# Expert rows scattered block by block to their tokens' rows, and a second attention that starts on the first batch

## The chip, the cores and the metric

One core of one Trainium2 chip runs the whole program. The metric is the device time of one execution in microseconds (us). Times of stretches come from one profiled execution; times on a trace's clock count from the start of its span.

## The reference

Two decoder layers in post-norm form work on x of 2 batches x 512 tokens x 256 channels. Each layer is an attention, a cross attention and a feed-forward part, and after each of the six parts x becomes the layer norm of x plus the part's result. Three parts matter here: the mixture of experts that ends the first layer, the layer norm behind it, and the self attention that opens the second layer:

```python
# first layer, third part: 8 experts, 2 of them per token, and one shared expert
_, idx = jax.lax.top_k(logits + rb, K)
w = jax.nn.softmax(jnp.take_along_axis(logits, idx, axis=-1), axis=-1)
h = jnp.einsum('bsd,edh->bseh', x, W1) * jax.nn.silu(jnp.einsum('bsd,edh->bseh', x, W3))
expert_out = jnp.einsum('bseh,ehd->bsed', h, W2)
...
out = out + jnp.einsum('bsh,hd->bsd', hs, Ws2)
...
# second layer, first part: 16 heads of 16 channels, no projections
q = x * rotation_params[None, :, None, :]
k = x * entangle_params[None, :, None, :]
v = x
attn_weights = jax.nn.softmax(jnp.einsum('bhid,bhjd->bhij', q, k) * scale, axis=-1)
```

## The kernel before

The program is written by hand for five engines. Each engine has its own list of instructions and works through it in order; semaphores tie the lists together. TensorE is PE, VectorE DVE, ScalarE ACT, GpSimd POOL; SyncE (SP) only issues DMAs. The 1024 tokens are 8 tiles of 128 rows, tiles 0 to 3 being batch 0 and 4 to 7 batch 1.

**Experts.** The routing on DVE gives every pair of token and chosen expert (16 x 128 pairs) a row in a buffer of 23 blocks x 128 rows, `xs_scr`. POOL scatters the tokens' rows there with 16 indirect DMAs (L1632). The block loop then runs 23 times: SP loads a block (L1863), PE transposes it (`turn_rows`), multiplies by the gate and up weights (`gate_or_up`), transposes the hidden rows (`turn_hidden`) and multiplies by the down weights (`down_block`); ACT and DVE do what lies between, DVE's `block_out` (L1217) copies the result from PSUM to one of two buffers `ys`, and SP stores it to `ys_scr` (L1868). When all blocks are stored, POOL gathers the two rows of each token with 16 indirect DMAs (L1641), and DVE adds them, weighted (`combine`, L1242). The shared expert's last product, `shared_out`, is 8 groups of 4 x 2 matmuls at the end of the block loop; DVE adds each to x (`add_bank`, L864).

**Layer norm and second attention.** DVE's `row_stats` and `half_moments` make mean and variance, ACT the root (`roots`, L1345), DVE's `half_normalised` (L845) the new rows, four tiles at a time. POOL reorders each tile's channels (L1647), PE transposes it, ACT copies it to `xT`. DVE's `split` (L816, L818, L825) and POOL's `third` (L1588) cut a scaled piece of `xT` into three bf16 parts; there are 8 pieces of 128 x 512, for keys and queries of 2 halves of channels of 2 batches. SP copies the parts into stacks, one group of 8 heads after the other (`stage_keys`, `stage_queries`, L1711). The attention works in 8 quads of 4 heads. For each quad PE first makes the scores with queries as rows (`row_piece`, L530), DVE takes each row's maximum (`maxima`, L1008), and SP carries the maxima to the query stack through DRAM (`max_rows`, L1738 and L1741); then PE makes the scores again, transposed and less the maximum (`score_piece`, L542), ACT takes the exponential (L1407) and PE multiplies by the values (L553). PE's list puts 28 row pieces, two to each `maxima` instruction, ahead of the first score piece:

```python
for r in range(steps + LEAD):          # 16 + 12
    row_piece(r)
for quad in range(QUADS):
    pe.wait_ge(sm[f"negm_in{quad % 2}"], 48 * (quad // 2 + 1))
```

Before the change all 8 splits lie ahead of the first `maxima` on DVE, and SP issues all 48 stack copies and the 2 MB load of the next part's context (L1888) ahead of the first maxima.

Of the kernel before, what the change touches and what calls it, by code (L numbers as in the profile page):

```python
# [17 lines left out]
F32 = mybir.dt.float32  # L18
# [50 lines left out]
YG_RING = 8  # L69
# [25 lines left out]
def decoder(nc, a, out):  # L95
    with ExitStack() as ctx:
# [38 lines left out]
        block_at = sb("block_at", [1, BLOCKS], U32)  # L135
        rbias = sb("rbias", [P, E])
# [65 lines left out]
        ys = [pool4[:, 1024 + i * D:1024 + (i + 1) * D] for i in range(2)]  # L202
        yg = [values[:, i * D:(i + 1) * D] for i in range(YG_RING)]
        positions = idx8[:, 0:2 * TT]
        wmat_ring = [wmat[:, i * 512:(i + 1) * 512] for i in range(4)]
# [26 lines left out]
        ys_scr = nc.dram_tensor("ys_scr", [BLOCKS * P, D], F32, kind="Internal").ap()  # L232
# [16 lines left out]
        ys_stored = [sem(f"ys_stored{i}") for i in range(2)]  # L249
        yg_in = [sem(f"yg_in{i}") for i in range(YG_RING)]  # L250
# [29 lines left out]
        VALUE_TILES = (0, TT, TT + B)  # L280
# [6 lines left out]
        V_EARLY = 6  # L287
        mark = {}
# [8 lines left out]
        def _(pe):  # L297
# [205 lines left out]
            def attention(i, keys):  # L503
# [54 lines left out]
                pe.wait_ge(act_free, ar.n)  # L558
                for r in range(steps + LEAD):
                    row_piece(r)  # L560
# [61 lines left out]

# [32 lines left out]

            turn_rows(0)
# [14 lines left out]
            pe.wait_ge(shared_down_in, 16)  # L671
            pe.wait_ge(dve_free, mark["shared_dve"][-1])
            shared_out(0)
            turn_hidden(BLOCKS - 1)
            shared_out(1)
            down_block(BLOCKS - 1, offsets[BLOCKS - 1])
            for t in range(2, TT):
                shared_out(t)

# [17 lines left out]
            for t in range(TT):  # L697
                pe.wait_ge(x_by_dim, t + 1)
                transpose_tile(lambda c: xd[:, t * D + c * P:t * D + (c + 1) * P])
            pe.wait_ge(act_free, ar.n)  # L700
            mark["xT3"] = ar.n
            attention(1, T)
# [14 lines left out]
            pe.wait_ge(ctx_in, 32)  # L717
# [64 lines left out]
        def _(dve):  # L782
# [214 lines left out]
            def attention(i, keys, ln):  # L997
# [38 lines left out]
                maxima(0)  # L1036
                maxima(1)
# [176 lines left out]
            def block_out(j):  # L1214

                wait(dve, ys_stored[j % 2], 16 * (j // 2))
                emptied(dve.tensor_copy(ys[j % 2], bank()[:, 0:D]))  # L1217

            dve.wait_ge(raw_in, 16 * 2)
# [8 lines left out]
            dve.wait_ge(scattered, 16 * 2 * TT)  # L1228
            add_bank(0)
            add_bank(1)  # L1230
            block_out(BLOCKS - 1)
            for t in range(2, 5):
                add_bank(t)

            def combine(t):

                if t + 5 < TT:
                    add_bank(t + 5)
                for k in range(2):
                    n = 2 * t + k  # L1240
                    dve.wait_ge(yg_in[n % YG_RING], 16 * (n // YG_RING + 1))
                    dve.scalar_tensor_tensor(xt_(t), yg[n % YG_RING], chosen_weights[:, k * TT + t:k * TT + t + 1],  # L1242
                                             xt_(t), ALU.mult, ALU.add).then_inc(combined, 1)
                    dve.wait_ge(combined, n + 1)

            layernorm_start(combine)
            layernorm_end(2, combine, ahead=0)


            step(dve.tensor_scalar(rot_scaled[:, :], rotent[:, 0:DC], QK_SCALE, None, ALU.mult))  # L1250
            sync()
            dve.wait_ge(act_free, mark["xT3"])
            for b in range(B):
                for c in range(DC):
                    cols = slice(c * N + b * T, c * N + (b + 1) * T)
                    split(xT[:, cols], [kparts(j, N)[:, cols] for j in range(3)], rotent[:, DC + c:DC + c + 1], kparts_ready,
                          wmat_ring)
                    split(xT[:, cols], [p[:, cols] for p in qparts], rot_scaled[:, c:c + 1], qparts_ready, wmat_ring)
            attention(1, T, 3)
# [67 lines left out]
        def _(act):  # L1327
# [58 lines left out]
            def attention(i, keys):  # L1386
# [10 lines left out]
                for quad in range(QUADS):  # L1397
                    for m in range(steps):
# [5 lines left out]
                        act.wait_ge(sm["score_full"], n + 1)  # L1404
# [576 lines left out]
```

## Time and profile before

| | us |
|---|---|
| median of 3 runs (lowest, highest) | 1065.94 (1065.51, 1069.66) |
| profiled execution, its own time | 1066.52 |
| its span | 1064.7 |
| busy in the span: PE, DVE, ACT, POOL | 897.7, 703.7, 432.9, 138.9 |
| block loop, first transpose to last `block_out` | 441.7 to 583.4 |
| last `block_out` to the first score piece of the second attention | 583.4 to 661.3 |

The busy times are sums over stages that have different limits: PE is busy through the block loop and through the attentions, and much less between the two. What the change is worth is read from that part.

### The profile page before, as it was taken

Reading aid. Unit: us, or ns where it says so; the run is one execution under the profiler, and the core shown is the slowest. Engines: PE = TensorE matmul, PEld = TensorE weight load, DVE = VectorE, ACT = ScalarE, POOL = GpSimd, SP = SyncE. Lnnn points to the kernel's source line nnn. Section 1 sums busy time; section 2 is a strip of 40 time slices with the busy share of each in tenths; the row PEclk is TensorE's granted clock in tenths of the full one; section 3 lists DMA queues with packets and bytes.
Section 4 is the critical chain, followed back from the end, with each engine's and each line's share of the span. In section 5 each row is a group of like instructions: output and inputs, shape, how many; then the busy total and the mean of one; then the engine's idle time right before and its main releaser. Section 6 shows DMA issues by size and latency. Waiting matters only on the chain. (4 is left out here: it accounts for less than half of the span.)

```text
span 1064.7 us, 12023 instructions
## 1 busy us (share of the span) xinstructions
PE 897.7 (84%) x4054; PEld 407.6 (38%) x4054; DVE 703.7 (66%) x1154; ACT 432.9 (41%) x832; POOL 138.9 (13%) x170
## 2 busy tenths in 40 slices
PE   6988898999999879799999524999686799965995
PEld 2565552222222245366667400222232122233663
DVE  4677787788888254136732695887466788659675
ACT  0200411588888933122221311777512177742122
POOL 2200230000000012300000750000123000012111
PEclk9986996799999988899999855999788599998898
DMA  8770268000023373211110265011121001110001
GB/s 279 203 239 10 48 156 161 8 3 8 23 73 110 98 283 139 74 40 50 41 49 30 80 145 176 9 26 26 55 76 49 9 10 25 25 35 1 1 1 40
DMA packets 73718, 77.52 MB, mean 73 GB/s; under 512 B 23239, under 2 KB 59529, under 8 KB 73001
## 3 DMA queue, kind: packets, MB, share of 16 engines
q1 hardware_dynamic: 71868, 72.45, 23.7%
q0 software_dynamic: 1792, 4.33, 1.3%
q8 instruction: 33, 0.54, 0.2%
q14 instruction: 25, 0.20, 0.1%
HBM read 40.08 MB, written 10.17 MB: 47 GB/s over the span
## 5 line engine op out<-in xcount | busy, mean ns | idle before, releaser
L1008 DVE TENSOR_REDUCE negmax<-row_banks 128x1 f32<-128x1024 f32 (+1 forms) x256 | 301.2, 1217 | 74.7 <-PE row_banks L530 74.7
L530 PE MATMUL row_banks<-arena 100*128 100x512 bf16 (+1 forms) x512 | 211.6, 434 | 47.6 <-DMA arena<-parts 24.2
L542 PE MATMUL act_bank<-arena 99*128 99x512 bf16 x512 | 193.5, 392 | 18.8 <-DMA arena<-max_scr 12.9
L530 PEld LDWEIGHTS row_banks<-arena 100*128 100x128 bf16 (+1 forms) x512 | 48.0, 102 | 219.1 <-DVE negmax L1008 155.4
L316 PE MATMUL row_banks<-arena,parts 128*128 (+1 forms) x324 | 92.3, 425 | 0.5 <-ACT parts L1362 0.5
L1407 ACT ACTIVATE pool<-act_bank,maskbias 128x512 f32<-128x512 f32 x128 | 81.3, 687 | 15.4 <-PE act_bank L542 15.0
L542 PEld LDWEIGHTS act_bank<-arena 99*128 99x128 bf16 x512 | 49.1, 99 | 100.2 <-ACT pool L1407 29.5
L1407 ACT ACTIVATE xT<-act_bank,maskbias 128x512 f32<-128x512 f32 x128 | 80.7, 690 | 10.7 <-PE act_bank L542 10.2
L1407 ACT ACTIVATE pool<-act_bank 128x512 f32<-128x512 f32 x128 | 70.3, 598 | 27.5 <-PE act_bank L542 27.2
L1407 ACT ACTIVATE xT<-act_bank 128x512 f32<-128x512 f32 x128 | 70.2, 606 | 17.7 <-PE act_bank L542 17.6
L553 PE MATMUL out_bank<-pool,arena 128*32 128x512 f32 x512 | 70.2, 621 | 0.4
L553 PE MATMUL out_bank<-xT,arena 128*32 128x512 f32 x512 | 68.2, 605 | 2.1 <-ACT xT L1407 2.1
L316 PEld LDWEIGHTS row_banks<-arena,parts 128*128 128x128 f32 x324 | 54.8, 191 | 16.7 <-issue 12.5
L864 DVE TENSOR_TENSOR x<-row_banks,x 128x256 f32<-128x256 f32 x48 | 20.0, 417 | 58.0 <-PE row_banks L316 41.4
L1212 DVE TENSOR_TENSOR pool<-row_banks,pool 128x512 f32<-128x512 f32 x23 | 15.9, 692 | 63.2 <-PE row_banks L316 63.2
L316 PE MATMUL row_banks<-xT,wmat 128*128 128x512 f32 x96 | 45.5, 634 | 10.1 <-DMA wmat<-in_ret_qk 8.7
L1543 POOL COPY arena<-arena 128x256 f32<-128x256 f32 (+1 forms) x24 | 11.7, 496 | 271.6 <-PE out_bank L553 266.8
L316 PE MATMUL act_bank<-arena,parts 128*128 x92 | 45.2, 615 | 1.1 <-ACT parts L1433 1.1
L1407 ACT ACT_TABLE_LOAD x3 | 3.8, 1283 | 97.4 <-PE act_bank L542 97.4
L1438 ACT ACTIVATE pool<-act_bank 128x512 f32<-128x512 f32 x23 | 13.7, 597 | 70.7 <-PE act_bank L316 70.7
L1588 POOL TENSOR_TENSOR parts<-pool,parts 128x512 bf16<-128x512 f32 (+1 forms) x22 | 25.7, 1170 | 98.2 <-DVE parts L825 98.2
L1369 ACT COPY arena<-act_bank 128x256 f32<-128x256 f32 x16 | 6.0, 372 | 79.3 <-PE act_bank L316 79.3
(218 smaller groups left out, 1218.9 us busy)
## 6 DMA issues: line engine op xcount, KB each, us to landing
arena<-parts SPq DMA_DIRECT2D x144, 128.0 KB, 2.4
arena<-in_w SPq DMA_DIRECT2D x26, 512.0 KB, 6.2
arena<-parts SPq DMA_DIRECT2D x24, 256.0 KB, 7.7
arena<-wmat SPq DMA_DIRECT2D x28, 128.0 KB
xs_scr<-in_zeros SPq DMA_DIRECT2D x1, 2944.0 KB, 12.6
parts<-xs_scr SPq DMA_DIRECT2D x23, 128.0 KB, 2.1
ys_scr<-pool SPq DMA_DIRECT2D x23, 128.0 KB, 1.7
arena<-in_table SPq DMA_DIRECT2D x4, 512.0 KB, 7.5
```

The lines of the kernel that those rows point to most:

```text
L316: last = pe.matmul(dst, l, r, start=(i == 0), stop=(i == len(pairs) - 1))
L530: last = pe.matmul(row_double[double % 2][:, half * 512:(half + 1) * 512], qstack[0:row_rows, u * T + t * P:u * T + (t + 1) * P], kstack[0 ...
L542: pe.matmul(act_bank[n % NS][:, :], kstack[0:KROWS - 1, keys_at(u, k * P, P)], qstack[0:KROWS - 1, u * T:(u + 1) * T], start=True, stop=Tr ...
L553: last = pe.matmul(out_bank[h * VW:(h + 1) * VW, :], quad_values[quad % 2][:, at:at + VW], weights[(quad * steps + k * QH + h) % 8], start ...
L864: emptied(dve.tensor_tensor(xt_(t), bank()[:, 0:D], xt_(t), ALU.add))
L1008: dve.tensor_reduce(negmax[:, d * columns:(d + 1) * columns], row_double[n % 2].rearrange("p (c n) -> p c n", c=columns), X_AXIS, ALU.max, ...
L1212: emptied(dve.tensor_tensor(hs[j % 2], bank()[:, :], hs[j % 2], ALU.mult))
L1369: act.copy(v0[:, b * H:(b + 1) * H, k, 0:HD], full[:, 0:D].rearrange("p (h d) -> p h d", h=H))
L1407: act.activation(weights[n % 8], act_bank[n % NS][:, :], ACT.Exp, bias=maskbias[:, at:at + 1] if i == 0 else 0.0).then_inc(sm["probs_ready ...
L1438: emptied(act.activation(hs[j % 2], bank()[:, :], ACT.Silu))
L1543: pool.tensor_copy(quad_values[quad % 2].rearrange("p (x two) -> p x two", two=2)[:, 0:each, 0], values[:, quad * each:(quad + 1) * each]) ...
L1588: pool.tensor_tensor(p[2][0:n, cols], ring[thirds[0] % len(ring)][0:n, :], p[1][0:n, cols], ALU.subtract).then_inc(ready, 1)
```

## The change

Five things are changed together.

1. While the block loop starts, POOL scatters each pair's number (`pair_ids`, one word) to the pair's row of a small table in DRAM, `target_scr`, with 16 more indirect DMAs. SP loads the table in two DMAs of single words (`targets`, 128 x 4 and 128 x 19).
2. In the block loop SP stores no more. POOL scatters each finished block with one indirect DMA to `y_scr`, row by row to the place of its pair; `ys` has four buffers. After the last block SP loads both rows of a tile with one plain DMA of 256 KB, 8 in all; the 16 gathers are gone.
3. The shared expert's groups 0 to 3 run ahead of the block loop, and groups 4 to 7 stay at its end.
4. The layer norm, the transposes, the splits and the values go batch by batch. DVE does batch 0's four splits ahead of the last three tiles of batch 1, and batch 1's four splits between the maxima of quad 0 and quad 1. ACT issues the query stack's copies for the first group of heads; batch 1's stacks follow the first and the second `max_rows` on SP.
5. The context is loaded in 4 pieces of 512 KB during quads 4 to 7.

```diff
+            pool.wait_ge(ids_in, 16 * 2)
             for n in range(2 * TT):
...
                 pool.indirect_dma_start(
-                    yg[n % YG_RING], None, ys_scr[:, :],
-                    bass.IndirectOffsetOnAxis(ap=positions[:, k * TT + t:k * TT + t + 1], axis=0)
-                ).then_inc(yg_in[n % YG_RING], 16)
+                    target_scr[:, :], bass.IndirectOffsetOnAxis(ap=positions[:, n:n + 1], axis=0),
+                    pair_ids[:, n:n + 1], None).then_inc(ids_scattered, 16)
+            for j in range(BLOCKS):
+                if j in (0, YS_RING):
+                    pool.wait_ge(targets_in[j // YS_RING], 16)
+                pool.wait_ge(dve_free, mark["blocks"]["down"][j])
+                pool.indirect_dma_start(
+                    y_scr[:, :], bass.IndirectOffsetOnAxis(ap=targets[:, j:j + 1], axis=0),
+                    ys[j % YS_RING], None).then_inc(ys_stored[j % YS_RING], 16)
...
-            for j in range(BLOCKS):
-                if j + XS_RING < BLOCKS:
-                    load_rows(j + XS_RING)
-                store_rows(j)
-
-            sp.wait_ge(kparts_ready, 12 + 1)
+            for j in range(BLOCKS - XS_RING):
+                load_rows(j + XS_RING)
+                if j == 1:
+                    sp.wait_ge(ids_scattered, 16 * 2 * TT)
+                    for part in range(2):
+                        of_blocks = slice(0, YS_RING) if part == 0 else slice(YS_RING, BLOCKS)
+                        sp.dma_start(targets[:, of_blocks],
+                                     target_scr.rearrange("(j p) o -> p (j o)", p=P)[:, of_blocks],
+                                     allow_slow_non_contiguous=True).then_inc(targets_in[part], 16)
+            for i in range(YS_RING):
+                sp.wait_ge(ys_stored[i], 16 * len(range(i, BLOCKS, YS_RING)))
+            y_pairs = y_scr[0:2 * N, :].rearrange("(k t p) d -> t p k d", k=2, p=P)
+            for t in range(TT):
+                sp.dma_start(upper[:, 2 * t * D:2 * (t + 1) * D].rearrange("p (k d) -> p k d", k=2),
+                             y_pairs[t]).then_inc(yg_in[t], 16)
...
+            pe.wait_ge(shared_down_in, 16)
+            pe.wait_ge(dve_free, mark["shared_dve"][TJ - 1])
+            for t in range(TJ):
+                shared_out(t)
             turn_rows(0)
...
             layernorm_start(combine)
-            layernorm_end(2, combine, ahead=0)
...
+            half_normalised(2, 0)
+            row_stats(TJ, combine)
+            split_half(0)
+            for t in range(TJ + 1, TT):
+                row_stats(t, combine)
+            half_moments(1)
+            half_normalised(2, 1)
+            attention(1, T, 3, lambda: split_half(1))
...
                 maxima(0)
+                second_half()
                 maxima(1)
...
                 for r in range(steps + LEAD):
+                    if r == 4:
+                        second_half()
+                        pe.wait_ge(act_free, ar.n)
                     row_piece(r)
...
                 max_rows(0)
+                late_stacks(0)
                 max_rows(1)
+                late_stacks(1)
```

On DVE, between the last `block_out` and the second quad's maxima, the order was this (rows that repeat are left out; `rotent` marks a key's split, `rot_scaled` a query's, `negmax` the maxima):

```order
L842 RECIPROCAL rstd<-sd 128x4 [waits ln_sd]
L845 TENSOR_SCALAR x<-x,meanvar,rstd 128x256 [waits dve_step]
L1242 SCALAR_TENSOR_TENSOR x<-arena,chosen_weights,x 128x256 [waits yg_in6]
L845 TENSOR_SCALAR x<-x,meanvar,rstd 128x256 x3
L816 TENSOR_SCALAR parts<-xT,rotent 128x512 [waits kparts_ready,act_free,dve_step]
L818 SCALAR_TENSOR_TENSOR wmat<-xT,rotent,parts 128x512 [waits dve_step]
L825 CAST parts<-wmat 128x512 [waits dve_step]
L816 TENSOR_SCALAR parts<-xT,rot_scaled 128x512 [waits qparts_ready]
L1008 TENSOR_REDUCE negmax<-row_banks 128x2 [waits row_full1] x8
L1015 STREAM_TRANSPOSE negmax_t<-negmax 128x32 [waits row_free1]
```

and is now:

```order
L855 RECIPROCAL rstd<-sd 128x4 [waits ln_sd]
L1256 SCALAR_TENSOR_TENSOR x<-arena,chosen_weights,x 128x256 [waits yg_in4]
L829 TENSOR_SCALAR parts<-xT,rotent 128x512 [waits kparts_ready,act_free]
L829 TENSOR_SCALAR parts<-xT,rot_scaled 128x512 [waits kparts_ready]
L1256 SCALAR_TENSOR_TENSOR x<-arena,chosen_weights,x 128x256 [waits yg_in7]
L858 TENSOR_SCALAR x<-x,meanvar,rstd 128x256 x3
L1021 TENSOR_REDUCE negmax<-row_banks 128x2 [waits row_full1] x8
L1036 TENSOR_TENSOR negparts<-negres,negparts 128x32 [waits dve_step]
L829 TENSOR_SCALAR parts<-xT,rotent 128x512 [waits kparts_ready,act_free]
L829 TENSOR_SCALAR parts<-xT,rot_scaled 128x512 [waits qparts_ready]
L1021 TENSOR_REDUCE negmax<-row_banks 128x2 [waits row_full1] x8
```

Four splits now lie between the tiles of batch 1, and four between the maxima of quad 0 and those of quad 1.

On PE, at the door of the second attention, the order was this (L331 transposes a tile, L530 is a row piece):

```order
L331 MATMUL act_bank<-cst,arena 128x128 [waits act_free,x_by_dim]
L331 MATMUL act_bank<-cst,arena 128x128
L530 MATMUL row_banks<-arena 128x512 [waits q_staged0,k_staged0,act_free,rows_loaded0,dve_free]
L530 MATMUL row_banks<-arena 128x512 x3
L530 MATMUL row_banks<-arena 128x512 [waits row_free1]
```

and is now:

```order
L536 MATMUL row_banks<-arena 128x512 [waits k_staged0,rows_loaded0,q_staged0,dve_free]
L536 MATMUL row_banks<-arena 128x512 x3
L337 MATMUL act_bank<-cst,arena 128x128 [waits act_free,x_by_dim]
L337 MATMUL act_bank<-cst,arena 128x128
L536 MATMUL row_banks<-arena 128x512 [waits row_free1,act_free]
L536 MATMUL row_banks<-arena 128x512
L536 MATMUL row_banks<-arena 128x512 [waits row_free1]
```

Four row pieces come ahead of batch 1's transposes; the other 24 still stand ahead of the first score piece.

## Rows read from the trace of the kernel before

**Rows 1.** Stretches: us; busy PE, PEld, DVE, ACT, POOL; PE clock, DMA share, GB/s.
```profile
435.20:441.70 6.50, 0.18 (x2) 0.03 (x1) 0.69 (x1) 0.00 (x0) 2.33 (x3) 0.84 0.32 108
...
631.40:661.30 29.90, 14.27 (x28) 1.96 (x28) 19.60 (x22) 0.00 (x0) 3.18 (x4) 0.50 0.71 209
661.30:758.80 97.50, 91.29 (x489) 25.40 (x490) 66.11 (x92) 73.01 (x138) 6.19 (x9) 0.96 0.09 23
```

**Rows 2.** Timeline (start, us, engine, line, operation), end of the block loop.
```profile
582.67 10.52 PE L316 MATMUL row_banks<-parts,arena 128*128 128x256 f32 x48
582.97 0.43 DVE L1217 COPY pool<-row_banks 128x256 f32<-128x256 f32 x1 [1.33 <-PE row_banks L316]
...
593.03 0.60 PE L331 MATMUL act_bank<-cst,parts 128*128 128x128 f32 x4
...
600.41 0.27 ACT L1459 COPY arena<-act_bank 64x128 f32<-64x128 f32 x1
...
600.70 1.28 ACT L1345 ACT_TABLE_LOAD   x1
...
602.54 1.40 DVE L845 TENSOR_SCALAR x<-x,meanvar,rstd 128x256 f32<-128x256 f32 x4
```

**Rows 3.** The same view, second half of the layer norm.
```profile
603.86 1.01 DVE L1242 SCALAR_TENSOR_TENSOR x<-arena,chosen_weights,x 128x256 f32<-128x256 f32 x2
...
608.44 0.99 DVE L1242 SCALAR_TENSOR_TENSOR x<-arena,chosen_weights,x 128x256 f32<-128x256 f32 x2
...
609.93 0.38 DVE L837 BATCH_NORM_AGGREGATE meanvar<-stats 128x2 f32<-128x6 f32 x4
...
610.88 1.99 DVE L845 TENSOR_SCALAR x<-x,meanvar,rstd 128x256 f32<-128x256 f32 x4
611.36 2.55 POOL L1647 COPY arena<-x 128x256 f32<-128x256 f32 x4 [2.83 <-DVE x L845]
```

**Rows 4.** Timeline, the first three splits on DVE.
```profile
615.18 0.49 DVE L816 TENSOR_SCALAR parts<-xT,rotent 128x512 bf16<-128x512 f32 x1 [1.80 <-issue]
...
616.83 0.48 DVE L816 TENSOR_SCALAR parts<-xT,rot_scaled 128x512 bf16<-128x512 f32 x1
...
619.24 0.48 DVE L816 TENSOR_SCALAR parts<-xT,rotent 128x512 bf16<-128x512 f32 x1
```

**Rows 5.** Timeline, the start of the second attention.
```profile
633.72 9.41 DVE L1008 TENSOR_REDUCE negmax<-row_banks 128x2 f32<-128x1024 f32 x8
...
644.18 7.06 DVE L1008 TENSOR_REDUCE negmax<-row_banks 128x2 f32<-128x1024 f32 x6
...
650.69 0.48 SPq L1738 DMA_DIRECT2D max_scr<-negparts  x1
658.03 1.88 SPq L1741 DMA_DIRECT2D arena<-max_scr  x3
...
661.31 0.61 PE L542 MATMUL act_bank<-arena 99*128 99x512 bf16 x1 [11.34 <-DMA arena<-max_scr]
```

**Rows 6.** DMA issues by line: KB each, median us from issue to landing.
```profile
mkv_scr<-arena SPq DMA_DIRECT2D x2, 128.0 KB, 2.4
...
wmat<-in_x_Wq SPq DMA_DIRECT2D x1, 256.0 KB, 2.9
```

**Rows 7.** One line's instructions: ns min/median/max, first and last start.
```profile
L1641 POOL DMA_INDIRECT arena<-ys_scr,idx x16: 942/946/1201, 585.4 to 604.4; - x16
```

**Rows 8.** DMA queue: packets, MB, share of 16 engines' span.
```profile
q1 hardware_dynamic: 71868, 72.45, 23.7%
```

**Rows 9.** Timeline, the start of the block loop and its sixth block.
```profile
439.61 3.11 SPq L1863 DMA_DIRECT2D parts<-xs_scr  x4
...
442.92 3.73 PE L316 MATMUL act_bank<-arena,parts 128*128 x4 [0.55 <-ACT parts L1433]
...
455.05 1.88 PE L316 MATMUL act_bank<-arena,parts 128*128 x4
...
470.56 0.38 PE L331 MATMUL act_bank<-cst,parts 128*128 128x128 f32 x2
```

More of the change, by code:

```diff
@@ L248, in decoder @@
         xs_in = [sem(f"xs_in{i}") for i in range(XS_RING)]
-        ys_stored = [sem(f"ys_stored{i}") for i in range(2)]
-        yg_in = [sem(f"yg_in{i}") for i in range(YG_RING)]
+        ys_stored = [sem(f"ys_stored{i}") for i in range(YS_RING)]
+        ids_in, ids_scattered, targets_in = sem("ids_in"), sem("ids_scattered"), [sem(f"targets_in{i}") for i in range(2)]
+        yg_in = [sem(f"yg_in{t}") for t in range(TT)]
         combined = sem("combined")
@@ L696, in _, with transpose_by_dim @@
             mark["weights_used"] = ar.n
[L697 to L702, printed above, removed]
+            def transpose_by_dim(half):
+                for t in range(half * TJ, (half + 1) * TJ):
+                    pe.wait_ge(x_by_dim, t + 1)
+                    transpose_tile(lambda c: xd[:, t * D + c * P:t * D + (c + 1) * P])
+                mark["xT3", half] = ar.n
+            transpose_by_dim(0)
+            attention(1, T, lambda: transpose_by_dim(1))
             for t in range(TT):
@@ L1214, in block_out @@
             def block_out(j):
-                wait(dve, ys_stored[j % 2], 16 * (j // 2))
-                emptied(dve.tensor_copy(ys[j % 2], bank()[:, 0:D]))
+                wait(dve, ys_stored[j % YS_RING], 16 * (j // YS_RING))
+                emptied(dve.tensor_copy(ys[j % YS_RING], bank()[:, 0:D]))
+            dve.wait_ge(scattered, 16 * 2 * TT)
+            for t in range(TJ):
+                add_bank(t)
             dve.wait_ge(raw_in, 16 * 2)
@@ L1404, in attention @@
                         act.wait_ge(sm["score_full"], n + 1)
+                        if n == 4 and first_weights_free is not None:
+                            act.wait_ge(rest_ready, first_weights_free)
                         k, h = divmod(m, QH)
@@ L1533, in preset, with attention @@
                 pool.wait_ge(ones_ready, 2 * presets[0])
-            def attention(i, keys, between=lambda: None):
+            def attention(i, keys, second_half=lambda: None):
                 sm, pieces = att_sems[i], keys // P
@@ L1567, in attention @@
                 normalise(2, 1)
-                between()
                 normalise(3, 4)
@@ L1649, in _, with half_by_dim, thirds_of_half @@
+            def half_by_dim(half):
+                for t in range(half * TJ, (half + 1) * TJ):
+                    pool.wait_ge(x_ready, 2 * TT + t + 1)
+                    pool.tensor_copy(xd[:, t * D:(t + 1) * D].rearrange("p (c d h) -> p c d h", c=DC, d=HD),
+                                     xt_(t).rearrange("p (c h d) -> p c d h", c=DC, d=HD)).then_inc(x_by_dim, 1)
+            half_by_dim(0)
             preset()
-            for b in range(B):
+            def thirds_of_half(b):
                 for c in range(DC):
@@ L1652, in _ @@
                     cols = slice(c * N + b * T, c * N + (b + 1) * T)
-                    third([kparts(j, N) for j in range(3)], cols, kparts_ready, wmat_ring)
-                    third(qparts, cols, qparts_ready, wmat_ring)
-            pool.wait_ge(values_ready, VALUE_TILES[1])
-            attention(1, T)
+                    third([kparts(j, N) for j in range(3)], cols, kparts_ready, late_rests)
+                    third(qparts, cols, qparts_ready, late_rests)
+            thirds_of_half(0)
@@ L1657, in _ @@
+            half_by_dim(1)
+            attention(1, T, lambda: thirds_of_half(1))
             for b in range(B):
```

134 lines of the change are left out of this document (75 added, 59 removed).

## The prediction

> **What bounds the kernel now.** I read the stretches first, then the timeline from the end of the block loop to the second attention, then the DMA rows. In the attention's steady part PE is busy for 91.3 of 97.5 us, at a granted clock of 0.96 of full speed: work for PE itself bounds it [rows 1]. Just ahead of that, from 631.4 to 661.3, PE is busy for 14.3 of 29.9 us and was granted 0.50, which is the lower of its two levels, 1.2 GHz. So the time that can be won lies between the last block's result, at 583.0 [rows 2], and the first score piece, at 661.31 [rows 5]. The reader is to see there one engine after the other holding the end:
>
> - PE works off six shared groups, 48 matmuls in 10.52 us [rows 2], that is 1.75 a group; DVE's adds go at that pace.
> - ACT's copies for the weights end at 600.7, and only then come its table load and the root; DVE's first normalisation starts at 602.54 [rows 2].
> - POOL reorders batch 1 from 611.36, and DVE's first split starts 3.8 later, at 615.18 [rows 3, 4].
> - Eight splits, then 14 maxima from 633.72 to 651.2 [rows 4, 5].
> - SP first sends the maxima at 650.69, although those of quad 0 were ready at 644.2, because all stacks and the context load stand ahead of it; the store then takes until 658.03 [rows 5].
>
> Behind 661.31 the change leaves PE's work as it is, so the sum asks one thing: when does the first score piece start? I work on the clock of the profiled execution: 1066.52 us, span 1064.7, 0.58 above the median of the runs.
>
> **Start of the block loop.** Four shared groups (4 x 1.75 = 7.0) move into a stretch of 6.5 us in which PE is busy for 0.18 [rows 1]. They cost some 0.6 at its end. But PE then enters the first block without a pause: the first gate product took 3.73 after the pause and takes 1.88 later [rows 9]. Net -1.2.
>
> **The detour of the pair numbers.** SP may load the table when the 16 new scatters have landed. SP goes on at 439.61 [rows 9], when the last scatter of tokens has landed; with a landing of 2.4, as of the store in [rows 6], that one was issued at 437.2. An indirect DMA takes POOL (604.4 - 585.4) / 15 = 1.27 [rows 7], so the new ones end with an issue at 437.2 + 16 x 1.27 = 457.5 and land at 459.9. SP then issues the two table loads, some 1.2, and the rows of the sixth block at 461.1, which stand behind them in SP's list. With 2.4 for a load they are there at 463.5; PE wants them at 470.56 - 1.2 = 469.4 [rows 9]. So 5.9 us are in hand for the time that the table occupies the queue. It is 2944 separate words, 184 for each of 16 DMA engines. Lower bound: the store of 1024 pieces landed in 2.4, as fast as large ones [rows 6], and nothing is lost. Upper bound: each word costs what a packet costs on the mean, 0.237 x 16 x 1064.7 / 71868 = 56 ns [rows 8], so 10.3 us, and PE stalls 4.4. I take +1.0, nearer to the store, whose row is the nearest in kind. Start and detour together: -0.2. The scatters of the blocks (23 x 1.27 in a loop of 140 us) and four buffers hide beside PE; SP's stores leave a queue that waits for nothing else.
>
> **From the last block to the first normalisation.** The last `down_block` follows one shared group instead of two, so `block_out` ends at 583.4 - 1.75 = 581.65. Its scatter lands 2.5 later, and the plain load of 256 KB takes 2.9 [rows 6]: 587.1. DVE is free of adds at about 586.9, since PE's groups end four groups (7.0) earlier. Four tiles at (608.44 - 603.86) / 3 = 1.53 [rows 3] and the moments, 0.4: 593.7. Later tiles' loads come faster than DVE takes them, some 1.3 apart at the 209 GB/s of another busy stretch [rows 1]. ACT ends its copies at 600.7 - 7.0 = 593.7, then the table load 1.28 (now with a small activation, 0.3) and 0.56 to DVE's normalisation [rows 2]: it starts at 595.85, 6.7 earlier than before. DVE idles some 2 us for ACT.
>
> **Batch 0's splits.** POOL starts 0.5 after DVE and the first split 3.8 after that, as before [rows 3, 4]: 600.2; the normalisation (2.0) and tile 4 fit in between. A split takes 1.65 when first and 2.41 after [rows 4]: 1.65 + 3 x 2.41 = 8.9, to 609.1. Meanwhile SP copies key parts and ACT issues six query copies. I price ACT's issues as SP's, 0.6, so the stacks are in place near 610.5; at twice that, 614, still ahead of need.
>
> **Batch 1's tiles and quad 0's maxima.** Three tiles 4.6, moments to normalisation 0.95, normalisation 2.0 [rows 3]: 616.65. Two maxima find their row pieces ready. The next need batch 1's transposes: POOL from 615.15, plus 3.8 = 618.95, plus two matmuls at 0.45. That leaves a gap of 0.8. Eight maxima take 9.41 [rows 5] and the small steps behind them 1.05: 627.9.
>
> **Batch 1's splits and the door.** Another 8.9: 636.8. PE's list holds 28 row pieces ahead of the first score; two banks are filled in advance, so the last double piece waits until four of quad 1's maxima are done, 4 x 1.18 = 4.7: 641.5, and the pieces 0.9 and a start: 642.5. The maxima of quad 0 are sent at 627.9 and land long before. What is late next is thus DVE, no longer SP.
>
> **Sum.** 661.31 - 642.5 = 18.8, and 0.2 from the loop: 19.0 less. 1066.52 - 19.0 = 1047.5; less the 0.58, I forecast **1047.0**.
>
> **A rule against the change.** All 16 gathers that ran on POOL beside DVE's adds and sums took 942 to 1201 ns, median 946 [rows 7], so DVE cost one of them 0.26 at most. The Trainium skill's page SBUF — State Buffer (section SBUF: two separate sides) says that a DMA issued by GpSimd gets its descriptors written through a port that DVE can hold for a whole instruction, and advises SP or ACT instead; the change goes the other way with 23 stores. The page puts such a DMA at about 620 ns alone and 3100 beside a copy; by that the sum would be some 2.5 later, an estimate from that page. By the row it stays as it is.
>
> **Rivals.**
>
> - *The table is slow, at 56 ns a word or a little more.* For: no row has single words. Against: the store of 1024 pieces. The sum with 4.4 to 5.5 instead of 1.0: 1050.4 to 1051.5.
> - *The same queue, far slower: slower than before.* SP's list puts block 5's rows behind the table. The point of decision is 5.9 + 1.0 + 19.0 = 25.9 us for the table, 141 ns a word. At 180 ns the table takes 33.1, PE stalls 27.2, and the time is 1047.0 - 1.0 + 27.2 = 1073.2. Between this and the case above lies a stall of 14.6 to 25.3, which ends within half a per cent of today's time. Against both: they need 2 to 3 times the mean of packets that are mostly larger.
> - *POOL's issue is held up by DVE at the end.* Only the last scatter is on the path. One held instruction costs 0.3 [rows 7], and 0.4 to 0.8 more if DVE then also misses its tiles: 1047.3 to 1048.1. This is the skill's rule in this kernel's rows. It is within the forecast's spread, but a mechanism of its own.
> - *The gain is partly given back in the attention.* Twelve late stack copies stand on SP between the second and third `max_rows`, and four context pieces in quads 4 to 7. A store of maxima behind a large load took 7.3 [rows 5]. If each of these five places costs 1.0 to 1.5: 1052 to 1054.5. Against: the copies need some 8 us, and by the old spacing there are about 11.
> - *The first batch enters at once, or not at all.* If scores could start when quad 0's maxima land, 627.9 plus two trips of 2.4, the time would be 1037.2. PE's list, with 28 pieces first, speaks against. If on the other hand SP or ACT staged too late for the early maxima, the second half would catch up and the gain be some 10: 1056.
>
> **How the numbers follow.** Chances: forecast 0.60, slow table 0.11, the stall in between 0.03, far slower 0.04, POOL held up 0.08, given back 0.08, at once 0.03, not at all 0.03. The forecast's own spread is about 3 either way: POOL's reorder and ACT's issues by 1, the tiles by 1, the table by 1. The range 1043.5 to 1053.5 takes in that spread, the slow table, POOL and most of the give-back, some 0.83 in all. Half a per cent, about what a measurement of this kernel can tell from no change, is 5.3 us. Above 1071.3 lies only the far slower table, 0.04; from 1060.6 to 1071.3 the stall in between, 0.03; all others are below. Faster 0.93, same 0.03, slower 0.04.
>
> **What would show it.** In the new profile: PE busy in the hole ahead of block 0 and a first gate product near 1.9; block 5's transpose without a long wait on DMA; the first normalisation 6 to 7 us earlier; four splits, eight maxima, four splits on DVE with no long hole; the first score piece released by DVE's maxima and not by the DMA of maxima, some 18 to 20 us earlier; quads as long as before. It is wrong if PE waits for `xs_scr` in block 5 by more than 5 us, if the first score waits for DMA, or if quads 2 to 7 grow.

## The result and the profile after

The changed kernel takes **1056.85 us** (median of 5 runs, 1054.43 to 1058.42) against 1066.05 of the kernel before in the same job; the ratio is 0.990, interval 0.9882 to 0.9917. It is faster, by 9.2 us, half of the 19 us forecast, and 3.35 above the upper end of the forecast's range. The profiled execution took 1055.86, its span is 1054.0; that is 10.66 less than the profiled one of before.

The timeline of the changed kernel at the start of the block loop (PE and SP), beside [rows 9]:

```profile
435.20 7.07 PE L322 MATMUL row_banks<-parts,arena 128*128 128x256 f32 x32
439.64 14.94 SPq L1917 DMA_DIRECT2D parts<-xs_scr  x5
446.46 0.69 PE L337 MATMUL act_bank<-cst,parts 128*128 128x128 f32 x2 [4.19 <-DMA parts<-xs_scr]
447.70 3.77 PE L322 MATMUL act_bank<-arena,parts 128*128 x4 [0.55 <-ACT parts L1453]
```

The four shared groups fill the hole as meant, from 435.20 to 442.27, and SP issues the first rows at 439.64, as before (439.61). But the rows are late: PE waits for them until 446.46, 4.19 us. The first gate product, forecast at 1.9, takes 3.77, and starts 4.78 later than before. The second takes 2.74 instead of 1.88, so at its end block 0 is 5.65 later. The DMA issues from 434 to 472 (line, KB each, median us from issue to landing) show what shared the DMA engines with those rows. First the row loads of the kernel before, then the changed kernel:

```profile
parts<-xs_scr SPq DMA_DIRECT2D x7, 128.0 KB, 2.0
```

```profile
parts<-xs_scr SPq DMA_DIRECT2D x8, 128.0 KB, 6.2
target_scr<-pair_ids,idx POOLq DMA_INDIRECT x16, 5.8
xs_scr<-x,idx POOLq DMA_INDIRECT x4, 2.4
...
targets<-target_scr SPq DMA_DIRECT2D x1, 2.0 KB, 3.4
targets<-target_scr SPq DMA_DIRECT2D x1, 9.5 KB, 4.0
```

A load of a block's rows lands after 6.2 instead of 2.0; POOL's scatters of pair numbers, 128 words or 512 bytes in all each, land after 5.8, where its scatters of whole token rows land after 2.4. The stretches of the changed kernel (us; busy PE, PEld, DVE, ACT, POOL; PE clock, DMA share, GB/s) say the same of the engines:

```profile
437.00:442.00 5.00, 5.00 (x25) 4.30 (x23) 1.27 (x3) 0.00 (x0) 3.88 (x4) 1.00 0.33 90
442.00:452.00 10.00, 5.25 (x9) 2.12 (x8) 0.42 (x1) 0.80 (x2) 7.56 (x9) 0.71 0.37 34
452.00:470.00 18.00, 17.45 (x62) 9.89 (x61) 2.92 (x5) 4.51 (x10) 7.03 (x8) 0.97 0.30 38
```

From 442 to 452 the DMA engines are busy for 37% and move 34 GB/s; in the 5 us before, 33% moved 90 GB/s. They are as busy as before and move little more than a third as much. From the end of the loop on (timeline, DVE, ACT, SP and PE), beside [rows 2 to 5]:

```profile
586.89 0.42 DVE L1231 COPY pool<-row_banks 128x256 f32<-128x256 f32 x1 [1.40 <-PE row_banks L322]
590.15 3.96 SPq L1935 DMA_DIRECT2D arena<-y_scr  x8
593.07 1.01 DVE L1256 SCALAR_TENSOR_TENSOR x<-arena,chosen_weights,x 128x256 f32<-128x256 f32 x2 [0.61 <-DMA arena<-y_scr]
599.43 1.28 ACT L1487 ACT_TABLE_LOAD   x1
601.37 1.98 DVE L858 TENSOR_SCALAR x<-x,meanvar,rstd 128x256 f32<-128x256 f32 x4
605.76 0.49 DVE L829 TENSOR_SCALAR parts<-xT,rotent 128x512 bf16<-128x512 f32 x1 [0.44 <-ACT xT L1357]
625.93 7.06 DVE L1021 TENSOR_REDUCE negmax<-row_banks 128x2 f32<-128x1024 f32 x6 [1.08 <-PE row_banks L536]
634.16 0.37 SPq L1790 DMA_DIRECT2D max_scr<-negparts  x1
644.20 2.17 PE L536 MATMUL row_banks<-arena 96*128 96x512 bf16 x4 [10.11 <-DVE negmax L1021]
648.51 0.63 PE L548 MATMUL act_bank<-arena 99*128 99x512 bf16 x1
```

Here each step comes as forecast, only later. Beside the forecast's times, each less the 0.2 that its sum takes off for the loop, the last `block_out` ends 5.9 late (587.31), the first normalisation comes 5.7 late, the first split 5.8, the send of quad 0's maxima 6.5, the first score piece 6.2 (648.51 for 642.3). It waits for nothing of its own any more: PE's row pieces ahead of it wait for DVE's maxima. In the kernel before it waited 11.34 for a DMA [rows 5]. Two more us went behind the door:

```profile
648.50:657.80 9.30, 9.30 (x27) 2.54 (x26) 6.26 (x11) 4.78 (x8) 0.00 (x0) 0.50 0.02 3
657.80:668.60 10.80, 10.80 (x63) 3.21 (x62) 8.96 (x13) 8.26 (x16) 0.42 (x1) 1.00 0.56 149
```

In this view of stretches PE runs at the lower level, 1.2 GHz, for 9.3 us behind its first score piece; before, it was granted 0.52 over the 7.3 us behind 661.31. The account of the profiled gain: 12.80 at the first score piece (661.31 to 648.51), less 1.15 in the attention (its end, SP's load of the next `x_Wq`, comes 11.65 earlier), less 0.95 in the rest, which takes 306.2 instead of 305.3 from that load to the end of the span.

### The profile page after: what moved, and what is told of

Same layout as the page of the kernel before. It is cut to its first block and busy times, and to the rows that moved or that the text cites. A ratio compares the mean times of both kernels' runs of the same rounds, so it can differ in the third digit from the quotient of the medians.

```text
span 1054.0 us, 12038 instructions
## 1 busy us (share of the span) xinstructions
PE 898.8 (85%) x4054; PEld 407.8 (39%) x4054; DVE 703.5 (67%) x1154; ACT 433.9 (41%) x833; POOL 162.0 (15%) x193
## 5 line engine op out<-in xcount | busy, mean ns | idle before, releaser
L1021 DVE TENSOR_REDUCE negmax<-row_banks 128x1 f32<-128x1024 f32 (+1 forms) x256 | 301.0, 1216 | 66.3 <-PE row_banks L536 66.2
L1685 POOL DMA_INDIRECT y_scr<-pool,targets x23 | 23.2, 1009 | 106.7 <-DVE pool L1231 98.8
```

Source lines behind the costliest of these rows:

```text
L1021: dve.tensor_reduce(negmax[:, d * columns:(d + 1) * columns], row_double[n % 2].rearrange("p (c n) -> p c n", c=columns), X_AXIS, ALU.max, ...
L1685: pool.indirect_dma_start(y_scr[:, :], bass.IndirectOffsetOnAxis(ap=targets[:, j:j + 1], axis=0), ys[j % YS_RING], None).then_inc(ys_store ...
```

## The experiments

**1 to 4: what makes the first rows late, and what the shared groups are worth.**

The pair numbers later, still correct in their place:

```diff
+            for i in range(XS_RING):
+                pool.wait_ge(xs_in[i], 16)
             for n in range(2 * TT):
                 pool.indirect_dma_start(
                     target_scr[:, :], ...
...
-                if j == 1:
+                if j == 3:
                     sp.wait_ge(ids_scattered, 16 * 2 * TT)
```

> POOL waits until the rows of blocks 0 to 2 have landed before it issues the 16 scatters of pair numbers; the target loads move two blocks later on SP. Theory A (the single words in flight slow the first row loads): block 0's transpose starts near 442 as before, not 446.5, the first gate product takes about 1.9 instead of 3.8, and the time falls by 5 to 6.5, to about 1050.5. Theory B (any indirect scatter in flight slows the loads): the same here, since all 16 come later. Theory C (the start is late for another reason, the five loads at once or PE's clock): no change, 1056 to 1057.

Measured: 1046.33 (6 runs, 1045.09 to 1047.80), ratio to before 0.979, interval 0.9761 to 0.982. Timeline on PE, the start and the first score piece:

```profile
435.68 7.07 PE L322 MATMUL row_banks<-parts,arena 128*128 128x256 f32 x32
442.59 0.38 PE L337 MATMUL act_bank<-cst,parts 128*128 128x128 f32 x2
443.52 1.98 PE L322 MATMUL act_bank<-arena,parts 128*128 x4 [0.55 <-ACT parts L1453]
...
641.74 0.63 PE L548 MATMUL act_bank<-arena 99*128 99x512 bf16 x1
```

PE enters block 0 without a wait, and the first score piece comes at 641.74, 0.6 from the forecast's 642.3. Theory A and B hold, C falls. The gain on the changed kernel is 10.5, more than the 5 to 6.5 expected. Of the 9.4 between the two profiles, 6.8 lie at the first score piece, 2.1 in the attention (97.15 instead of 99.26) and 0.5 behind it. The 2.1 go with the clock, as PE is at the lower level for 3.0 us behind the first score piece instead of 9.3. They do not come with late rows as such: in the profile of 15, whose rows are as late as the changed kernel's, the attention takes 97.58, and 4.6 are lost behind it instead. Stretches with late scatters:

```profile
641.70:644.70 3.00, 3.00 (x8) 0.92 (x7) 2.52 (x3) 1.79 (x3) 0.00 (x0) 0.50 0.00 0
644.70:659.60 14.90, 14.38 (x81) 4.26 (x80) 12.66 (x21) 10.96 (x22) 0.42 (x1) 1.00 0.36 94
```

The scatters left out:

```diff
-            for n in range(2 * TT):
-                pool.indirect_dma_start(
-                    target_scr[:, :], ...
...
-        "spare_rows": (2 * N + np.arange(BLOCKS * P, ...
+        "spare_rows": np.arange(BLOCKS * P, ...
```

> The 16 scatters of pair numbers are left out; the target table is then the rows in order, so the expert results land in the wrong rows, with the same bytes and the same number of instructions. A: the first row loads land in about 2.1, block 0 starts near 442, time about 1050.5, as with the scatters issued late. C: 1056 to 1057. If the table costs more elsewhere (a stall in a later block that the late scatters still have), this is lower than the version with late scatters by that much; expected difference 0 to 1.

Measured: 1045.72 (4 runs). That is 0.6 less than with late scatters, within the spread of the runs.

Rows of 512 bytes at the early place:

```diff
-                    target_scr[:, :], bass.IndirectOffsetOnAxis(ap=positions[:, n:n + 1], axis=0),
-                    pair_ids[:, n:n + 1], None).then_inc(ids_scattered, 16)
+                    wide_scr[:, :], bass.IndirectOffsetOnAxis(ap=positions[:, n:n + 1], axis=0),
+                    ident, None).then_inc(ids_scattered, 16)
```

> The 16 scatters carry rows of 128 words (512 bytes, of a constant) into a scratch tensor of their own instead of single words; the target table is the rows in order, so the expert results land in the wrong rows. A (it is the single word that is dear, not the number of rows): the row loads land in 2 to 3.5, block 0 starts by 443, time 1050.5 to 1052. B (the count of rows scattered decides, or POOL's queue itself): the loads land as late as with words, near 6.8, and the time is 1056 to 1058.

Measured: 1045.49 (4 runs). Wide rows, 128 times the bytes, cost nothing; rival B falls. DMA issues:

```profile
parts<-xs_scr SPq DMA_DIRECT2D x9, 128.0 KB, 2.2
wide_scr<-cst,idx POOLq DMA_INDIRECT x16, 2.2
```

The shared groups back, on the version with late scatters:

```diff
-            for t in range(TJ):
-                shared_out(t)
             turn_rows(0)
...
-            shared_out(TJ)
+            shared_out(0)
             down_block(BLOCKS - 1, offsets[BLOCKS - 1])
-            for t in range(TJ + 1, TT):
+            for t in range(1, TT):
```

> On the version with late scatters, all eight shared groups and their additions go back behind the block loop, as before the change (one group ahead of the last block's product, seven behind it). By the prediction's sum: the start of block 0 costs 1.2 more (first gate product near 3.7), and the first normalisation of the last layer norm of this layer comes 6.7 later, so the time is 7 to 8 above the version with late scatters, about 1058. Rival (the loads of the expert results and ACT's root hold the end anyway, so the groups are hidden): 0 to 2 above.

Measured: 1060.57 (5 runs, 1057.94 to 1060.96), 14.2 more than with late scatters; the mechanism holds, the size was off. In the profiles block 0's second product comes 3.24 later (1.65 of it because SP issues the first rows at 441.77 instead of 440.12, which the groups don't explain), and the first normalisation moves from 594.58 to 604.73, so 6.9 more behind the loop where 6.7 were expected. The first score piece is 10.15 later. The last 4.0 lie behind the attention, with the same work there: 309.7 instead of 305.7 from `x_Wq` on. The granted clock differs there. These are the 50 us from 190 behind `x_Wq`, one line each from the changed kernel, the one with late scatters, and this one:

```profile
937.80:987.80 50.00, 34.55 (x104) 22.17 (x104) 39.28 (x74) 8.27 (x20) 8.64 (x9) 0.76 0.00 0
```

```profile
928.90:978.90 50.00, 33.94 (x104) 21.72 (x104) 39.50 (x73) 8.80 (x22) 8.64 (x9) 0.80 0.00 0
```

```profile
939.40:989.40 50.00, 34.73 (x94) 22.12 (x95) 39.08 (x73) 7.48 (x18) 8.65 (x9) 0.69 0.00 0
```

**5 to 7: which part of the change moves the door.** All on the version with late scatters.

All tiles and splits first, as before:

```diff
-            split_half(0)
-            for t in range(TJ + 1, TT):
-                row_stats(t, combine)
...
+            layernorm_end(2, combine, ahead=0)
+            split_half(0)
+            split_half(1)
+            attention(1, T, 3)
```

> On the version with late scatters (1046.3), the order of before among the engines: all eight tiles, all eight splits, then the maxima; the lists of SP and the moved groups stay as after the change. Theory (DVE is serial, and PE's list holds 28 row pieces ahead of the first score, which wants both batches' splits and 12 maxima in either order): the first score piece comes 0 to 2 later than 641.7, time 1046 to 1048.5. Rival (the first batch's early entry is what the change is worth): about 10 more, 1056.

Measured: 1046.07 (6 runs, four of 1045.18 to 1046.36 and two of 1050.9). The first score piece comes 57.7 after SP's load of the expert results (582.17 to 639.86), against 58.4 with the first batch early (583.35 to 641.74). The early entry, by itself, is worth nothing: PE's list holds 28 row pieces either way, and DVE must do the same work for them.

SP's list as before, on top of that:

```diff
+            for b in range(B):
+                stacks_of_group(DC + b)
+            sp.dma_start(sbk(ctxT1), chunked(a["ctxT_dim"])).then_inc(ctx_in, 16)
+            collect(1)
-            collect(1, context_part, lambda b: stacks_of_group(DC + b))
```

> On the version before this one (splits first), SP's list as before the change as well: all stacks and the whole context load stand ahead of the first send of maxima. Theory (SP was the late one before): maxima of quad 0 are ready near 637, SP comes free near 640 and its store lands behind the context load near 648, first score piece near 650.5, so 8 to 10 slower than splits first, about 1055. Rival (DVE holds the door anyway): within 2 of it.

Measured: 1057.34 (4 runs), 11.3 more than the version before it. Timeline, SP and PE:

```profile
636.70 0.61 SPq L1967 DMA_DIRECT2D arena<-in_ctxT_dim  x1
637.36 0.49 SPq L1790 DMA_DIRECT2D max_scr<-negparts  x1
645.30 1.89 SPq L1793 DMA_DIRECT2D arena<-max_scr  x3
...
648.76 0.61 PE L548 MATMUL act_bank<-arena 99*128 99x512 bf16 x1 [8.42 <-DMA arena<-max_scr]
```

The maxima's store, issued behind the context load, takes 7.9 until the next step, where 5 takes 1.5 (634.38 to 635.89), and PE waits 8.42 for it, as it waited 11.34 before the change. The spans of the two profiles differ by 13.0: 8.6 at the door (66.3 from the load of the results to the first score piece, instead of 57.7), 4.0 behind the attention (310.2 instead of 306.2 from `x_Wq` on), and 0.4 elsewhere.

DVE's second splits behind two quads of maxima:

```diff
                 maxima(0)
-                second_half()
                 maxima(1)
+                second_half()
```

> On the version with late scatters, DVE does the maxima of quads 0 and 1 ahead of the second batch's splits, and SP stages the second batch behind the maxima of quad 1; two of ScalarE's weight buffers lie elsewhere, so that it need not wait for those splits. Theory (the door waits for DVE's list alone): the first score piece comes some 9 earlier, near 632; then PE waits 5 to 7 for the splits in the third quad; time 2 to 5 less, 1041 to 1044.5. Rival (DVE has no slack later, its work is only moved): 1046 to 1047.

Measured: 1050.19 (6 runs, 1048.51 to 1051.80): slower by 3.9, so neither expectation. The door does open earlier: the first score piece comes at 634.73 instead of 641.74, with the load of the results 1.9 later, so by 8.9. But in the third quad PE waits for the splits, and its clock falls once more:

```profile
645.00:650.00 5.00, 0.00 (x0) 0.00 (x0) 4.86 (x7) 0.00 (x0) 2.82 (x3) 0.69 0.69 185
650.00:654.00 4.00, 3.18 (x12) 0.64 (x12) 3.12 (x3) 1.19 (x2) 0.86 (x1) 0.50 0.75 202
654.00:658.00 4.00, 4.00 (x16) 1.19 (x16) 1.72 (x2) 1.91 (x4) 0.00 (x0) 0.61 0.69 184
```

A wait of 8.51 in one piece, at 650.82, costs that and a second stretch at 0.50.

**8: PE kept busy ahead of the door.** On the changed kernel:

```diff
+                    if i == 1 and r == 20:
+                        for n in range(26):
+                            pe.matmul(act_bank[n % NS][:, :], qstack[0:row_rows, 0:P],
+                                      kstack[0:row_rows, 0:512], start=True, stop=True)
                     row_piece(r)
```

> On the changed kernel itself, 26 matmuls whose results nobody reads stand on PE in its wait of 10.1 us ahead of quad 1's row pieces (from 634 to 644). Theory (after the first score, PE runs 9.3 us at the lower clock in the changed kernel, against 3.0 with late scatters, and that is what the second quad gives back): the clock is up by the first score piece or within 3 us of it, the third send of maxima comes 2 to 4 earlier behind the first score, and the time is 2 to 3.5 less than 1056.9, about 1054. Rival (the second quad waits for DVE whatever the clock): within 1 of 1056.9.

Measured: 1058.3 (6 runs, 1055.13 to 1059.26). It did not do what it was meant to: the clock rose during the extra matmuls and fell again in the 3 us of waiting behind them. Stretches:

```profile
640.00:643.00 3.00, 2.24 (x11) 0.79 (x9) 2.93 (x4) 0.00 (x0) 1.88 (x2) 1.00 0.76 206
643.00:646.00 3.00, 0.83 (x2) 0.13 (x2) 2.96 (x4) 0.00 (x0) 1.15 (x1) 0.82 0.75 200
646.00:649.00 3.00, 2.62 (x6) 0.40 (x6) 3.00 (x4) 0.00 (x0) 0.00 (x0) 0.50 0.38 108
```

The third send of maxima came 18.5 behind the first score piece instead of 20.2, so 1.7 of the 2 to 4 expected, and the rest behind the attention took 310.6 instead of 306.2. The extra matmuls need not be the cause of the 1.7: in the profile of 15, which has none, that send comes 18.4 behind. Whether a steadily busy PE would give back the 2 us stays open.

**9 and 10: parts of the change alone.** The scatter and the plain loads, without the moved groups, the order by batches and SP's shorter list (pair numbers late, the edits of 4, 5 and 6 together). ACT still issues six of the stack copies, so SP has 42 instead of 48:

> Of the whole change only the scatter of the expert results and the plain loads are left, with the pair numbers late: shared groups behind the block loop, splits first, SP's old list. Theory (each holder of the end hides the others: DVE's adds of eight groups hold the first normalisation as long as the gathers did, and SP's list holds the first score): 1064 to 1067, within 4 of the kernel before. Rival (the gathers alone cost 6 or more): below 1060.

Measured: 1065.44 (10 runs, 1062.1 to 1067.88), ratio 0.9954, interval 0.9934 to 0.9975. The time is as expected, one of its causes is not. The first normalisation does stay late, at 602.20 (602.54 before), but DVE has its moments at 599.3 and waits for ACT, whose table load and root stand behind the copies that follow PE's eight groups:

```profile
600.27 1.28 ACT L1480 ACT_TABLE_LOAD   x1
...
601.98 0.18 DVE L854 RECIPROCAL rstd<-sd 128x4 f32<-128x4 f32 x1 [2.68 <-ACT sd L1356]
```

Batch 1's normalisation comes at 611.24 (610.88 before), so up to there the scatter and the loads have won nothing. The first score piece is 4.5 earlier (656.80 for 661.31); that comes behind it, where the first split starts 2.0 earlier and SP, with 42 copies, sends the first maxima 4.8 earlier (645.85 for 650.69).

Only the groups, on the kernel before:

```diff
+            for t in range(TJ):
+                shared_out(t)
             turn_rows(0)
...
-                if t + 5 < TT:
-                    add_bank(t + 5)
```

> On the kernel before, only the shared groups and additions of the first four tiles move ahead of the block loop; gathers, order and SP's list stay. Theory: the start of block 0 gains about 1.2, and behind the loop the 16 gathers on POOL, 20 us long, still hold the first normalisation within 2 of before, with SP's list behind it: gain 1 to 3, 1063 to 1067. Rival (the groups alone held the end): gain of 6 or more.

Measured: 1063.14 (4 runs), ratio 0.9939, interval 0.9915 to 0.9962: its median is 5.7 below that of the kernel before in the same job (1068.80), where 1 to 3 were expected; between the two profiles it is 2.9. The gathers did not hold the first normalisation near 602: it comes at 596.00, 6.5 earlier than before. But they hold batch 1, for which DVE waits between the tiles:

```profile
601.82 0.93 DVE L1242 SCALAR_TENSOR_TENSOR x<-arena,chosen_weights,x 128x256 f32<-128x256 f32 x1 [0.89 <-DMA arena<-ys_scr,idx]
```

Its normalisation comes at 606.98 (610.88 before), so 3.9 of the 6.5 are left. From the first split to the send of the maxima, behind all stacks and the context load, it takes 35.5 as before: they are sent at 646.80, and the first score piece, at 657.82, is 3.5 earlier and waits 11.76 for that DMA.

**11, 13 to 15: what makes the words dear.** In place of the pair numbers, at the early place, pieces of other sizes and spacings, with the table in order as in 3. Rows of 64 and of 16 words take `ident[:, 0:64]` and `ident[:, 0:16]` in the diff of 3; single words `ident[:, 0:1]`, once into a column of their own, once with places multiplied by 64.

> On the changed kernel with its scatters at their early place, rows of 64 words (256 bytes, of a constant) instead of single words; target table is the rows in order, so the expert results land in the wrong rows. If the cost comes with any row below 512 bytes (then it is as dear as a word): landing near 5.8, block 0's transpose near 446.5, time 1055 to 1058. If only very small pieces are dear: landing 2 to 3, block 0 near 442.5, time 1045 to 1047.

> On the changed kernel with its scatters at their early place, rows of 16 words (64 bytes, of a constant), side by side in memory, instead of single words; target table is the rows in order, so the expert results land in the wrong rows. If what is dear is words that share a small piece of memory: landing 2 to 3, block 0's transpose near 442.5, time 1045 to 1047. If it is any piece below 256 bytes: landing 4 to 6, block 0 near 446, time 1053 to 1058.

> The same with single words (of a constant), each 256 bytes from the next in memory (its place is the pair's place times 64). If the size of the piece is what is dear: landing near 5.8, block 0 near 446.5, time 1055 to 1058, as with words side by side. If it is that they lie side by side: landing 2 to 3, block 0 near 442.5, time 1045 to 1047.

> On the changed kernel with its scatters at their early place: single words (of a constant), side by side, into a scratch tensor of their own; target table is the rows in order, so the expert results land in the wrong rows. If words side by side are dear: landing near 5.8, block 0's transpose near 446.5, time 1055 to 1058, as in the changed kernel. If it was the target table's own tensor: landing 2 to 3, time 1045 to 1047.

The kernel before took 1065.74 to 1068.80 (medians) in the jobs of these runs, 1066.05 in that of the changed kernel.

| 16 scatters of 128 pieces | time, us (runs) | rows of a block land after |
|---|---|---|
| none (2) | 1045.72 (4) | 2.1 |
| 512 bytes (3) | 1045.49 (4) | 2.2 |
| 256 bytes (11) | 1046.16 (4) | 2.2 |
| 64 bytes (13) | 1046.69 (4) | 2.1 |
| single words, 256 bytes apart (14) | 1046.89 (4) | 2.1 |
| single words, side by side (15) | 1057.21 (4) | 6.4 |
| the changed kernel | 1056.85 (5) | 6.2 |

The DMA issues of 14 and of 15:

```profile
parts<-xs_scr SPq DMA_DIRECT2D x9, 128.0 KB, 2.1
wide_scr<-cst,pair_ids POOLq DMA_INDIRECT x16, 2.1
```

```profile
parts<-xs_scr SPq DMA_DIRECT2D x8, 128.0 KB, 6.4
wide_scr<-cst,idx POOLq DMA_INDIRECT x16, 6.0
```

The same number of words, by the same instructions, from the same engine: 2.1 apart, 6.0 side by side. Neither the size of a piece nor their count is dear by itself, but single words written next to each other in DRAM; and the loads that run beside them land as late as they do. What the memory does there these runs don't show.

**12: the context in one piece.** On the version with late scatters, one load ahead of the first send of maxima as in the kernel before, and the four pieces gone:

```diff
+            sp.wait_ge(combined, 2 * TT)
+            sp.dma_start(sbk(ctxT1), chunked(a["ctxT_dim"])).then_inc(ctx_in, 16)
+            collect(1, late_stacks=lambda b: stacks_of_group(DC + b))
-            collect(1, context_part, lambda b: stacks_of_group(DC + b))
```

> On the version with late scatters (1046.3), the context is loaded in one piece again, ahead of the first send of maxima, instead of four pieces in the later quads. Theory (SP issues it near 615, and it has landed before quad 0's maxima are ready at 627.4; the four pieces cost nothing where they are): within 1.5 of 1046.3. Rival (the load delays the stacks of the second group or the store of maxima): 3 to 7 more.

Measured: 1045.82 (4 runs). SP issues it at 614.43 and sends quad 0's maxima at 627.10, as without it (627.38). The four pieces are no gain and no loss here. In this run the load is 12.7 ahead of the send, and the next step follows 1.5 behind it. In 6 the 36 stack copies put SP's send 3.0 later than in 5 and the load right ahead of it, and the next step came 7.9 behind.

## Why the forecast was right in direction and wrong in size

- **Start of the block loop, net -1.2: this step failed.** It measured +4.8 at the first gate product and +5.65 at the end of the second. The shared groups did what was said; what the step left out is what the added scatters do to the loads beside them. The pair numbers were given a landing of 2.4 and priced as a delay for whoever waits for the table. They landed after 5.8, and their cost fell on the first rows of the loop, which wait for nothing of theirs but share the DMA engines. With the scatters out of the way the step holds: block 0's second product comes 5.2 behind SP's first load (440.12 to 445.34) instead of 6.9 (439.61 to 446.48), 1.65 earlier. The prediction's sign of being wrong, a long wait for `xs_scr`, was looked for in block 5; it came in block 0.
- **The detour, +1.0 (0 to 4.4):** the table itself cost nothing. Its loads landed after 3.4 and 4.0, and PE is busy for all of 470 to 520. The lower bound was taken from a store of 1024 pieces [rows 6], and the right question, whether pieces lie side by side, was not asked.
- **A rule on small pieces.** The Trainium skill (DMA: Bandwidth & Descriptors, section Specifications) says that below 512 bytes a DMA engine does a read-modify-write. If that alone set the price, runs 11, 13 and 14 would have cost what the words cost, some 1056; they took 1046 to 1047. Words side by side did cost it. The same page of the Trainium skill (section Issuing engines are not separate DMA queues) says that DMAs of all issuers interleave on the same 16 engines; the trace agrees, with SP's rows at 6.2 while POOL's words were in flight.
- **Last block to first normalisation, splits, tiles, maxima, door:** right in order, and in size to within 0.5 for each. From the first normalisation to the first score piece the forecast has 46.65 (595.85 to 642.5); it took 47.14. DVE waits 2.09 for ACT's root, where 2 were forecast.
- **POOL held up by DVE** did not happen: the scatters of the blocks take 972 ns at the median, 1187 at most, and the loads that wait for the last one are issued 2.6 behind it.
- **What the sum left out behind the door:** 1.15 in the attention and 0.95 behind it, both at a lower granted clock for the same work (0.95 instead of 0.96, 0.86 instead of 0.87). With the 6.2 at the first score piece the profile is 8.3 above the sum. The rest of the 9.8 is the two profiled executions, 0.58 above the median before and 0.99 below it now. The rival with that name blamed the late stacks and the context pieces; the later quads are as long as before (12.1 to 12.2), and one whole load in place of the pieces changes nothing.
- **The order by batches** was read as one cause with SP's shorter list. It is not: all splits first takes the same time (5), and SP's old list costs 11.3 (6), 8.6 of it at the door. The rival "not at all" had the measured number, 1056, for another cause: no late staging held the early maxima, which wait for 1.08 in all. The gain is that of parts that hide one another. At the first score piece, in one profile each, the groups alone give 3.5 (10), run 9 gives 4.5, both together 12.6 (6), and SP's shorter list another 8.9 (5). Of the 20 us of the version with late scatters the changed kernel has about half. SP's list alone was not tried.

## The better version

The pair numbers issued once the first three blocks have landed: 1046.33, 0.979 of the kernel before, against 0.990 of the changed one, with intervals that do not touch. On top of it, all splits first (1046.07) or the context in one piece (1045.82) do as well, and are simpler; the two together were not tried.

## What to carry to other kernels

A DMA that nobody waits for still has a price: look at who else has a transfer in flight just then, and at what the neighbours wait for. Small indices or flags that are scattered into a dense column should be spread out, widened to 64 bytes, or issued where no load is urgent; of these only the last was run with the table read back from it. And before a chain is shortened at several places, ask of each whether it holds the end by itself; here the two runs with parts of the change showed 3.5 and 4.5 us at the first score piece, of the 21.5 that run 5 shows there.

## What the hardware showed that was not expected

- 16 scatters of 128 single words, side by side in DRAM, land after 6.0 and raise a neighbour's 128 KB load from 2.1 to 6.4; with 256 bytes between the words both take 2.1.
- PE's granted clock changes the time of identical work. The rest behind the second attention took 305.3 to 306.2 in 13 of the 17 profiles, at a mean clock of 0.86 to 0.87, and 309.7 to 310.6 in the other four (4, 6, 8 and 15), at 0.84 to 0.85. What decides between the two is not shown: 15 and the changed kernel, whose first rows are equally late, fall on either side, and the runs of one and the same kernel (5) lie up to 5.8 apart. So 4 us of a difference can come from far behind the edit.
